# Ten score units a batch instead of twelve, and another start, in a fused attention and expert kernel

**Profile.** The page is one execution under the profiler, slowest core; times in us unless marked ns, Lnnn a source line. Parts: engine busy times, 40 slices in busy tenths (PEclk is TensorE's granted clock), DMA queues, the critical chain, the costliest instruction groups (busy, mean ns, idle before and its releaser), DMA issues.

```text
span 903.9 us, 28619 instructions
## 1 busy us (share of the span) xinstructions
PE 781.6 (86%) x10932; PEld 447.7 (50%) x10932; DVE 642.6 (71%) x2477; ACT 548.9 (61%) x926; POOL 294.5 (33%) x302
## 2 busy tenths in 40 slices
PE   2488588988999989979999899999999999999992
PEld 1234244555555545545555555555555555555441
DVE  3888877877788777766678886756577666665743
ACT  0244545656666656656776666767677777777650
POOL 1300670037100627650220120776363320000675
PEclk9678889999999999999999999999999999999986
DMA  6600228544222424324332333443554443331232
GB/s 177 187 2 1 63 78 249 182 158 143 102 94 93 135 94 152 127 77 148 119 111 94 101 111 105 155 157 100 177 160 140 143 145 124 125 114 61 55 83 61
DMA packets 111589, 106.32 MB, mean 118 GB/s; under 512 B 13252, under 2 KB 86100, under 8 KB 111191
## 3 DMA queue, kind: packets, MB, share of 16 engines
q1 hardware_dynamic: 103256, 87.64, 29.2%
q0 software_dynamic: 8192, 16.79, 6.7%
HBM read 25.34 MB, written 33.04 MB: 65 GB/s over the span
## 4 chain that ended last, share of the span: by engine, by line
PE 43%; DVE 29%; POOL 12%; issue 9%; ACT 4%; DMA 2%; SPq 1%; POOLq 0%; DVEq 0%; ACTq 0%
PE pvbank L621 11%; POOL x_slots L829 7%; PE sbank L557 7%; PE sbank L566 6%; POOL yg L844 4%; ACT probs L741 3%; PE misc L495 3%; DVE hl L1200 2%; PE misc L534 2%; DVE pvs L1165 2%; PE misc L505 2%; DVE proj L1046 2%; PE ybank L656 2%; PE ybank L633 1%; DVE xhl L984 1%
## 5 line engine op out<-in xcount | busy, mean ns | idle before, releaser
L741 ACT ACTIVATE probs<-sbank 128x1024 f32<-128x1024 f32 x384 | 390.8, 1019 | 81.6 <-PE sbank L566 80.7
L621 PE MATMUL pvbank<-probs,vw 128*32 128x128 f32 x6144 | 255.2, 285 | 5.4 <-ACT probs L741 3.2
L844 POOL DMA_INDIRECT yg<-y_slots,pos_i x128 | 123.2, 963 | 193.7 <-DMA y_slots<-y_sb 112.2
L621 PEld LDWEIGHTS pvbank<-probs,vw 128*32 128x32 f32 x6144 | 148.3, 111 | 68.0 <-issue 26.5
L751 ACT ACTIVATE y_sb<-ybank,y_scale 128x128 f32<-128x128 f32 x156 | 57.4, 368 | 176.5 <-PE ybank L661 173.6
L829 POOL DMA_INDIRECT x_slots<-xhl,pos_i x128 | 127.9, 1000 | 97.4 <-DVE pos_i L1031 59.9
L557 PE MATMUL sbank<-idb,negb 64*128 64x256 bf16 (+1 forms) x768 | 154.6, 322 | 5.3 <-issue 5.3
L566 PE MATMUL sbank<-qT,kpad 32*128 32x512 f16 x768 | 152.5, 394 | 0.0
L1200 DVE SCALAR_TENSOR_TENSOR hl<-hbank,hh 128x256 f16<-128x256 f32 x156 | 65.7, 421 | 109.7 <-ACT hh L756 106.9
L816 POOL TENSOR_TENSOR rstd<-vare,mhalf 128x2 f32<-128x2 f32 x32 | 22.5, 706 | 309.9 <-DVE vare L946 309.2
L746 ACT ACTIVATE xgT<-ybank 128x256 f16<-128x256 f16 x156 | 60.0, 384 | 48.8 <-PE ybank L633 43.0
(11 more groups left out here) (163 smaller groups left out, 1160.0 us busy)
## 6 DMA issues: line engine op xcount, KB each, us to landing
wst<-wpack SPq DMA_DIRECT2D x156, 288.0 KB
xg<-x_slots SPq DMA_DIRECT2D x156, 64.0 KB
y_slots<-y_sb SPq DMA_DIRECT2D x156, 64.0 KB
x_slots<-zeros_h SPq DMA_DIRECT2D x2, 3264.0 KB, 14.8
out_y<-partial SPq DMA_DIRECT2D x32, 128.0 KB
x_slots<-xhl,pos_i POOLq DMA_INDIRECT x128
yg<-y_slots,pos_i POOLq DMA_INDIRECT x128
x_slots<-zeros_h SPq DMA_DIRECT2D x1, 1984.0 KB, 11.3
```

Source lines behind the costliest of these rows:

```text
L621: last = pe.matmul(strip[:, P:S] if kb else every_other(strip, odd), vw[pair(b)][:, (kb * GF + gf) * 32:(kb * GF + gf + 1) * 32], probs[u ...
L741: nc.scalar.activation(dst[:], src[:], ACT.Exp).then_inc(probs_ready, 1)
L844: pool.indirect_dma_start(yg[n % YG][:, t, k, :], None, y_slots[g], bass.IndirectOffsetOnAxis(ap=pos_i[:, k, c:c + 1], axis=0))\
```

**Timings so far.**

- time, median of three runs: 905.62 us
- time of the profiled execution: 905.69 us
- its span in the profile: 903.9 us
- TensorE busy (weight loads): 781.6 us, 86% (447.7 us)
- VectorE busy: 642.6 us, 71%
- ScalarE busy: 548.9 us, 61%
- GpSimd busy: 294.5 us, 33%
- mean granted TensorE clock: 0.951
- chain that ended last: TensorE 43%, VectorE 29%, GpSimd 12%, issue 9%

**Task.**

```python
xn = layernorm(x)                                    # x: (32, 256, 128)
q, k, v = heads(xn @ Wq.T), heads(xn @ Wk.T), heads(xn @ Wv.T) * sigmoid(heads(xn @ Wg.T))
q, k = rotary(rms_norm(q)) * q_gain, rotary(rms_norm(k))
a1 = causal_attn(q[..., :16], k[..., :16], v[..., :16], 1 / sqrt(16))
a2 = causal_attn(q[..., 16:], k[..., 16:], v[..., 16:], 1 / sqrt(16))
attn = concat([a1 - lam * a2, a1 + lam * a2]) @ Wo.T
top2, onehot = top_k(softmax(xn @ Wg_ffn), 2)        # normalised to sum 1
moe = sum_e score_e * (relu(xn @ W1[e] + b1[e]) @ W2[e] + b2[e])
out = x + attn + moe
```

**Modification.** A diagonal block of 128 keys and queries has four quarters of 64, of which the one with later keys and earlier queries is wholly masked. The twelve units of a slot become ten. For either pair of key heads there are five: LOW0 and LOW1 hold the lower 64 keys of a diagonal block, for both halves `f`, against its 128 queries; HIGH holds the upper 64 keys of both diagonal blocks against the upper 64 queries; FULL0 and FULL1 hold the full block, one for each `f`. Keys and values of the two halves are laid out so that one is in the lower and one in the upper partitions; for that the projection also writes values and gates of `f` 1 with their two 64-row halves exchanged. The tiles' steps are placed by half units (one tile every 10/3 halves, from half 70 on). The first batch's statistics, transposes and projection are put among the setup, and nine of the small loads are issued from ScalarE's queue. The row steps inside a slot move to fit ten units.

```diff
...
-UNITS = 12
+UNITS = 10
+HALVES = 2 * UNITS
...
-UNIT = []
-for _f in range(2):
-    for _g in range(0, KVH, 2):
-        UNIT += [(_f, 0, ((_g, 0), (_g + 1, 1))), (_f, 0, ((_g + 1, 0), (_g, 1))), (_f, 1, ((_g, None), (_g + 1, None)))]
+
+
+LOW0, LOW1, HIGH, FULL0, FULL1 = range(5)
+UNIT = [(gp, kind) for gp in range(2) for kind in (LOW0, LOW1, HIGH, FULL0, FULL1)]
 assert len(UNIT) == UNITS
...
-TILE_UNIT = 42
-X_UNIT = {TILE_UNIT + 2 * j: j for j in range(TILES)}
-IN_UNIT = {TILE_UNIT + 2 * j + 1: j for j in range(TILES)}
-OUT_UNIT = {TILE_UNIT + 2 * j + 3: j for j in range(TILES)}
-assert max(OUT_UNIT) < NB * UNITS
+
+TILE_HALF = 70
+X_HALF = {TILE_HALF + 10 * j // 3: j for j in range(TILES)}
+IN_HALF = {h + 2: j for h, j in X_HALF.items()}
+OUT_HALF = {h + 5: j for h, j in X_HALF.items()}
...
     turns = {0: ("pv_t", b - 1), 3: ("a_t", b - 1), 4: ("attn_out", b - 1)} if b > 0 else {}
-    for n, first in zip(rows, (1, 5)):
-        turns[first], turns[first + 1] = ("xn_t", n), ("proj", n)
+    for n, first, second in zip(ROWS[b], (1, 5), (2, 8)):
+        turns[first], turns[second] = ("xn_t", n), ("proj", n)
     if b < LAST:
-        turns[7], turns[8] = ("k_t", b + 1), ("q_t", b + 1)
+        turns[6], turns[7] = ("k_t", b + 1), ("q_t", b + 1)
...
+        def half_values(p, rows, high, f, c0, c1):
+
+            o = 16 + high * 256
+            return vw[p][rows, o:o + 256].rearrange("p (k g y) -> p k g y", k=T, g=KVH)[:, :, :, 8 * f + c0:8 * f + c1]
+
+        def full_values(p, c0, c1):
+            o = 16 + 2 * 256 + 32
+            return vw[p][:, o:o + 256].rearrange("p (g f y) -> p g f y", g=KVH, f=2)[:, :, :, c0:c1]
...
+        def keys(p, strip, kb, f):
+
+            return kpad[p][strip, kb, 1:3, :] if f else kpad[p][strip, kb, 0:4:3, :]
...
-            for dst, src in ((wproj_sb[:], w_proj), (id32[:], ident), (gain_sb[:], gain), (cos_sb[:], cos_t),
-                             (sin_sb[:], sin_t), (gfm_sb[:], gf_mask), (neg32[:], causal_neg),
-                             (woa_sb[:], wo_a), (wob_sb[:], wo_b), (lamc[:], lam_col), (b1_sb[:], b1)):
-                sp.dma_start(dst, src).then_inc(weights_in, 16)
+            for dst, src in ((id32[:], ident), (wproj_sb[:], w_proj)):
+                sp.dma_start(dst, src).then_inc(first_in, 16)
...
                 pe.wait_ge(misc_evacuated, TURN["proj", b] + 1)
                 for t in range(T):
-                    last = pe.matmul(misc[:, t * NPROJ:(t + 1) * NPROJ], xnT[:, t * P:(t + 1) * P],
-                                     wproj_sb[:], start=True, stop=True)
+                    pe.matmul(misc[:, t * PW:t * PW + NPROJ], xnT[:, t * P:(t + 1) * P], wproj_sb[:], start=True, stop=True)
+
+                turned = wproj_sb[:, D + KV:D + 3 * KV].rearrange("p (m f d) -> p m f d", f=2, d=HALF)[:, :, 1, :]
+                for t in range(T):
+                    for i in range(2):
+                        rows = slice(64 * i, 64 * i + 64)
+                        if t == 0:
+                            o = misc[rows, NPROJ:PW].rearrange("p (g s d) -> p s g d", s=2, d=HALF)
+                        else:
+                            o = misc[rows, PW + D + KV:PW + D + 3 * KV].rearrange("p (m f d) -> p m f d", f=2, d=HALF)[:, :, 1, :]
+                        last = pe.matmul(o, xnT[:, t * P + 64 * (1 - i):t * P + 64 * (1 - i) + 64], turned, start=True, stop=True)
                 last.then_inc(proj_psum, 1)
 
             def q_transposes(b):
@@ -528,10 +567,11 @@
...
             def score_unit(b, u, general):
-                f, kb, parts = UNIT[u]
+                gp, kind = UNIT[u]
                 bank = sbank[u % 2]
-
-                for n, (g, odd) in enumerate(parts):
-                    o = bank[:, n * 512:(n + 1) * 512].rearrange("p (r q) -> p r q", q=P)
-                    rows = slice(0, P) if kb else slice(64 * odd, 64 * odd + 64)
-                    m = rows.stop - rows.start
-                    pe.matmul(o[:, :, 0:m], negb[rows, :], idb[rows, rows].unsqueeze(1).to_broadcast([m, REP, m]),
-                              start=True, stop=False, skip_group_check=True)
-                for n, (g, odd) in enumerate(parts):
-                    strip = slice(32 * g, 32 * g + 32)
-                    o = bank[:, n * 512:(n + 1) * 512]
-                    if kb:
-                        rhs = qT[pair(b)][strip, :, P:S]
-                    else:
-                        rhs = qT[pair(b)][strip].rearrange("p r (c o q) -> p r c o q", c=2, o=2)[:, :, :, odd, :]
-                    last = pe.matmul(o, kpad[pair(b)][strip, f, kb * P:(kb + 1) * P], rhs, start=False, stop=not general,
-                                     skip_group_check=True)
+                banks = [(n, 2 * n + gp, bank[:, n * 512:(n + 1) * 512]) for n in range(2)]
+
+                if kind in (LOW0, LOW1, HIGH):
+                    for n, g, o in banks:
+                        rows = slice(64 * n, 64 * n + 64)
+                        if kind == HIGH:
+                            pe.matmul(o, neg2[rows].rearrange("p a k -> p (a k)"),
+                                      idb[rows, rows].unsqueeze(1).to_broadcast([64, 2 * REP, 64]),
+                                      start=True, stop=False, skip_group_check=True)
+                        else:
+                            pe.matmul(o.rearrange("p (r q) -> p r q", q=P)[:, :, 0:64], neg2[rows].rearrange("p a k -> p (a k)"),
+                                      idb[rows, rows].unsqueeze(1).to_broadcast([64, REP, 64]),
+                                      start=True, stop=False, skip_group_check=True)
+                if kind == HIGH:
+                    for kb in range(T):
+                        for n, g, o in banks:
+                            strip = slice(32 * g, 32 * g + 32)
+                            last = pe.matmul(o.rearrange("p (r k q) -> p r k q", k=T, q=64)[:, :, kb, :],
+                                             kpad[pair(b)][strip, kb, 2:4, :].rearrange("p a k -> p (a k)"),
+                                             qT[pair(b)][strip, :, kb * P + 64:(kb + 1) * P],
+                                             start=False, stop=not general, skip_group_check=True)
+                else:
+                    kb = kind == LOW1
+                    for n, g, o in banks:
+                        strip = slice(32 * g, 32 * g + 32)
+                        if kind in (LOW0, LOW1):
+                            last = pe.matmul(o, kpad[pair(b)][strip, kb, 0:2, :].rearrange("p a k -> p (a k)"),
+                                             qT[pair(b)][strip, :, kb * P:(kb + 1) * P],
+                                             start=False, stop=not general, skip_group_check=True)
+                        elif kind == FULL1:
+                            last = pe.matmul(o, kpad[pair(b)][strip, 0, 1:3, :].rearrange("p a k -> p (a k)"), qT[pair(b)][strip, :, P:S],
+                                             start=True, stop=not general, skip_group_check=True)
+                        else:
+                            for i in range(2):
+                                last = pe.matmul(o[64 * i:64 * i + 64], kpad[pair(b)][strip, 0, 3 * i, :], qT[pair(b)][strip, :, P:S],
+                                                 start=True, stop=not general, skip_group_check=True)
...
-                    pe.wait_ge(v_ready, at(b, 2, 2))
+                    pe.wait_ge(v_ready, at(b, 5, 5))
                     pe.wait_ge(pv_evacuated, at(b, 1, 1))
-                for n, (g, odd) in enumerate(parts):
-                    gf = 2 * g + f
-                    for r in range(REP):
-                        strip = pvbank[32 * r:32 * r + 32, f, :]
-                        last = pe.matmul(strip[:, P:S] if kb else every_other(strip, odd),
-                                         vw[pair(b)][:, (kb * GF + gf) * 32:(kb * GF + gf + 1) * 32],
-                                         probs[u % RING][:, n * 512 + r * P:n * 512 + (r + 1) * P],
-                                         start=(u % (UNITS // 2) == 0 and n == 0),
-                                         stop=(n == 1 and u % (UNITS // 2) == UNITS // 2 - 1), skip_group_check=True)
+                ring = probs[(b * UNITS + u) % RING]
+
+                for n in range(2):
+                    g = 2 * n + gp
+                    if kind == HIGH:
+                        parts = [(half_window(pair(b), 1, kb, g), kb * P + 64, 64, 64 * kb) for kb in range(T)]
+                    elif kind in (FULL0, FULL1):
+                        parts = [(full_window(pair(b), g, kind - FULL0), P, P, 0)]
+                    else:
+                        kb = kind - LOW0
+                        parts = [(half_window(pair(b), 0, kb, g), kb * P, P, 0)]
+                    for window, q0, nq, c0 in parts:
+                        for r in range(REP):
+                            c = n * 512 + r * P + c0
```

(113 more changed lines are left out.)

199 lines of the change are left out of this document (102 added, 97 removed).

**Forecast.** The prediction took TensorE to set the pace, with VectorE while two batches' rows share a slot. Ten slots of 2 us and 21 of 2.9 make 81 us, plus some 6 at the start: 819 us, range 792 to 848.

**Effect.** The kernel now needs 4.9% less time.

The changed kernel takes 861.75 us (median of four runs, 860.58 to 862.88), the one before 906.07 us beside it: a ratio of 0.951 (95% interval 0.949 to 0.953), 44.3 us faster. That is about half of the 87 us that were forecast, and outside the range. The profiled execution took 862.0 us.

A forecast was written before the change was run, and what follows sets the result against it.

The forecast's parts named there:

- that TensorE sets the pace in every slot: All slots: TensorE, busy 85.31 of 90 us in 220 to 310 us, sets the pace; a slot takes 26.4 us.
- TensorE's sum: Attention per slot: 17.2 us falls to 13.6, 3.6 less; the projection adds about 0.6, net 3.0 us on TensorE.
- the estimates of the new units: Attention units on TensorE: LOW 1.32 us each, FULL1 1.04, FULL0's scores in four pieces 1.25, HIGH 1.85.
- VectorE's added work: Each slot: some 0.7 us more on VectorE, from three more gate products and a wider projection copy.
- tiles stand closer to what they wait for: Tiles' matmuls in the slots: they stand closer to what they wait for; no size of its own given.
- The start: Before the first slot: first batch's statistics, at 14.45 us, move ahead beside the loads; some 6 us go.
- The way to a slower kernel: All slots: VectorE waits lower the granted clock; at 0.8 throughout, 27.5 us a slot, about 934 us; slower 0.02.

**Why the prediction was too low.**

**The main cause of the outcome.** Slot n runs from the n-th copy of the finished attention sums out of PSUM to the next one. Where the clock stays full the change takes 2.9 to 3.7 us a slot off TensorE, but before the change TensorE alone set the pace in only eight of the 31 slots, 22 to 29. In seven of them, slots 22 to 28, 19.0 of 25.7 us arrived (163.8 to 144.8 us). Slots 10 to 12 and 19 to 21 follow GpSimd's row transfers and gave 2.9 and minus 0.4 us. In slots 13 to 18 VectorE's chain shares the pace, and they gave 10.8 us of 18.2 us less TensorE busy time. In slots 3 to 9, which gave 8.3 us, the changed kernel waits longer for VectorE's copy, and TensorE's granted clock fell from 0.99 to 0.93. With slots 1, 2 and 29 to 31 and the start that makes 44 us instead of the 87 us forecast.

**The step that failed: that TensorE sets the pace in every slot.** The prediction read TensorE's 85.31 busy of 90 us in one stretch of the kernel before (220 to 310 us), took it for all slots, and multiplied its saving by all of them (2 us in ten early slots, 2.9 us in the other 21). Its mean slot of 26.4 us stands for slots of 20 to 34 us. The runs show three other limits in its place.

- *GpSimd.* The way from a group's first scatter to its first tile, up to 73 us, and the gathers at the end are one row of transfers, 1.28 us apart, that no unit count shortens. With half of these transfers left out in both kernels, the gain of ten units rises from 44 to 57 us, and slots 19 to 21 gain 9.5 us where they had lost 0.4. The page of before named GpSimd with 12% of the chain that ended last, and its busy digits stood mostly at 5 to 7 at these places, where a row of transfers of 0.97 us each, 1.28 us apart, can fill about three quarters; the prediction left both unused.
- *VectorE in slots 13 to 18, ahead of the change already.* Leaving out 2.1 us of small VectorE operations a slot made these six slots 7.5 us shorter before the change and 7.4 us after it (163.5 to 156.0 and 152.7 to 145.3 us). Over the whole kernel it gave 17 and 16 us, but not in the same places: slots 3 to 9 changed by 1.7 us before and by none after, and 4.9 us came off slots 22 to 28 of the changed kernel alone. The page had 29% of the chain on VectorE; its 71% of busy time looked like slack, but its operations stand in an order fixed in advance, and TensorE waits for some of them.
- *A longer wait and a lower clock in slots 3 to 9.* Here the prediction's reading of the kernel before holds: in slot 7 TensorE was busy 25.8 of 27.1 us, at full clock. The change lengthened the wait for the copy (next paragraph), and the clock fell. With that wait mended slot 7 ran at full clock with 22.8 us of TensorE work and took 24.8 us; as changed it was 23.8 us of work at a mean clock of 0.93, 2.1 us of waiting, and 25.9 us. With wait and amount of VectorE's work both taken out the seven slots took 180.7 instead of 187.4 us, at 0.96. How much of this is the clock and how much VectorE stays open, and so does what lowers the clock: in slots 15 and 16 of the changed kernel TensorE waits the same 2.05 us for the copy, and the clock stayed at 1.00.

The Trainium skill's "Perfetto Trace Analysis", in "Optimization Strategy", says that kernels can have "multiple regimes, where the most-contended engine changes over time". This trace agrees that the pace changes over time, though TensorE stays the busiest: before the change it was busy 160.9 of 163.8 us in slots 22 to 28 and 71.9 of 77.8 us in slots 19 to 21, where a cut of its work brought nothing.

**A cost that was not seen: a line that the diff leaves alone.** The statistics of the next rows are called at step 10. Of twelve units that is two ahead of the end; of ten it is the last, in front of the copy that TensorE waits for, and the wait grows from 0.29 to 2.05 us in slots with two batches' rows. Making this one move in the kernel before costs 25 us (931.3 us); undoing it in the changed kernel gives 11 us (850.8 us) and not the whole 25, as part of the wait comes back at the next things in VectorE's order (1.36 us of it in slot 7).

**TensorE's sum: close, with luck in it.** Forecast were 3.6 us a slot, and 3.0 with one batch's projection in it. Slots 22 to 28 have no projection and lost 3.7 us of busy time each (160.9 to 135.2 us in seven slots); slots 15 and 16, with two projections and the clock at 1.00 in both kernels, lost 2.9 us each (25.8 to 22.9 us), where the same sum makes 2.4. But the estimates of the new units were too high: 1.85 us for HIGH, measured 1.44; 1.25 us for FULL0, measured about 1.06 (0.41 for its four score pieces and 0.65 for its values). That is 1.2 us a slot. The sum came out even so because busy times of groups that overlap had been added up: added up in that way the attention's groups fell by 4.7 us a slot (119.8 to 86.9 us in seven slots), TensorE's busy time by 3.7.

**VectorE's added work: right.** Forecast were 0.7 us a slot, measured are 0.65 in slots 3 to 9 (155.42 to 160.00 us) and 0.7 in slots 13 to 18 (124.75 to 128.95 us). That tiles stand closer to what they wait for was right too: 5.0 us of waiting for VectorE's low part in slots 22 to 28, none before.

**The start: half.** Forecast were 6 us, 2.9 us came (first mask matmul at 34.86 instead of 37.73 us). The first statistics did move from 14.45 to 4.1 us, but the last of the small loads landed 6.06 us after its issue, at 11.95 us, where the last one took 1.85 us and landed at 7.84 us before; VectorE waits 5.1 us for it. ScalarE's queue had issued it no earlier (5.89 us) than the single queue had (5.99 us), and the 1,024 KB of the experts' weights and the next rows were now in flight beside it. That these hold it up was not tried. The Trainium skill's "DMA: Bandwidth & Descriptors", in "Issuing engines are not separate DMA queues", says that transfers issued by different engines end up on the same 16 DMA engines and interleave, and that only the issuing time is saved. The trace agrees: the last load was issued 0.1 us earlier and landed 4.1 us later.

**The way to a slower kernel.** It was said that waits on VectorE could let the granted clock fall. It did fall, from 0.951 to 0.899 on average, and the kernel was faster even so. It wasn't free: in the kernel with the statistics moved behind the copy, slots 7 and 8 hold the same work with 1.9 and 2.1 us of TensorE's waits, and took 24.8 us at a clock of 1.00 and 27.6 us at 0.88. Where VectorE's order is what holds, a full clock gives little back: with the wait for the copy filled with matmuls that nothing needs, slots 6 to 8 ran at 1.00 and took 0.2 to 1.4 us less each, slot 5 took 5.0 us more at a lower clock of its own, and the kernel took 865.2 us instead of 861.75.

Open is the rest. Slots 1 and 2 got 2.0 us longer (granted clock 0.84 before, 0.66 after); with the statistics moved behind the copy they took 61.5 instead of 64.6 us at 0.67, so the place accounts for that much whatever the clock. What lengthened slot 30 (20.6 to 23.1 us) was not isolated. And the parts don't add up to the whole gap between 819 and 861.75 us: by the runs, 13 us are GpSimd's and 11 us the statistics' place, which overlap (moving the call also made slots 10 to 12 4.1 us shorter). The remaining 19 us or so lie in slots that the prediction gave to TensorE, among them 13 to 18, which VectorE's chain limited before and after, in slots 3 to 9 with their lower clock, and in the start.

**What to carry to other kernels.**

Read the pace slot by slot before a saving is multiplied: an engine that is busy 86% of the span may set the time alone in eight slots of 31, and the shares of the other engines in the chain that ended last warn of it. When a loop gets fewer steps, look at every step number that the diff leaves alone: `if k == 10` went from two steps ahead of the end to the last step, the worst place, and one such line was worth 11 to 25 us. In a static order, what matters of a small operation is what stands behind it that another engine waits for.

**What the runs showed of the hardware.**

Four score matmuls of 64 array columns, two for each half of the output's partitions, took 0.41 us a unit, as two matmuls of 128 columns did (0.39 us): their rows are 398 ns each, so they ran side by side. And two slots with the same work and the same 1.9 us of TensorE's waits, in the kernel with both of VectorE's costs taken out, took 24.6 us at a granted clock of 1.00 and 26.1 us at 0.93: a lower clock did cost time, although TensorE had waits in both.
